# First normalisation moved over the batch border, another form for the variance addition, an output product moved into the last batch

## The edit

The first normalisation for batch b+2 is loaded and reduced in the last slots of batch b (load 22 and 23, statistics 26 to 29, the GpSimd part 30) and applied in slots 0 to 3 of batch b+1. The first batch keeps the old places for batch 1 (`X_FIRST`), and batch 30 in zero-based numbers (`nearly`) is written out, as it has nothing to load. The variance addition becomes `max(var + EPS, var)` with `scalar_tensor_tensor`, for both normalisations. The output product (L) of the last batch but one, which followed the last batch's slots, takes the places in the last batch where the groups K0, Q0, V0 and V1 of a next batch would stand, and its rows are stored there.

```diff
-X_STATS = (3, 3, 4, 4)
-X_RSTD = 5
-X_APPLY = (6, 6, 7, 7)
-X_LOAD = (0, 0, 1, 1)
+X_STATS = (26, 27, 28, 29)
+X_RSTD = 30
+X_APPLY = (0, 1, 2, 3)
+X_LOAD = (22, 22, 23, 23)
+X_FIRST = dict(load=(0, 0, 1, 1), stats=(3, 3, 4, 4), rstd=5, apply=(6, 6, 7, 7))
...
+LAST_STORE = {25: 0, 27: 1, 29: 2, 31: 3}
+INSTEAD = {("K", 0, 1): ("L", 0, -1), ("Q", 0, 1): ("L", 1, -1), ("V", 0, 1): ("L", 2, -1), ("V", 1, 1): ("L", 3, -1)}
...
-AFTER = tuple(zip([("L", n, -2) for n in range(TB)] + [("G", i, -1) for i in range(CB)]
-                  + [("L", n, -1) for n in range(TB)], (0, 1, 2, 0, 3, 4, 3, 4, 1, 2, 0, 1)))
-AFTER_HAD = ((0, ("G", 1, -2)), (1, ("G", 0, -2)), (2, ("G", 3, -2)))
+AFTER = tuple(zip([("G", i, -1) for i in range(CB)] + [("L", n, -1) for n in range(TB)], (1, 2, 0, 3, 4, 1, 2, 0)))
+AFTER_HAD = ((0, ("L", 3, -2)), (1, ("L", 1, -2)), (2, ("L", 2, -2)))
...
     for place, g in enumerate(ORDER):
+        g = INSTEAD.get(g, g) if last else g
...
+                        if X_LOAD[t] == n and not nearly and not last:
+                            load_x(b + 2, t)
                     if n in STORE and not first and not second:
                         store_row(b - 2, STORE[n])
+                    if n in LAST_STORE and last:
+                        store_row(b - 1, LAST_STORE[n])
...
             after = straight(AFTER, AFTER_HAD)
-            for part in after[:4 * TB]:
-                piece(*part, BATCH)
             for n in range(HEADS * TB, HEADS * (TB - 1) + TB + WEIGH_LAG):
                 weigh(BATCH - 1, n)
             turn_out(BATCH - 1, PAIRS - 1)
-            for part in after[4 * TB:]:
+            for part in after:
                 piece(*part, BATCH)
...
-                            if not last and X_APPLY[t] == n:
+                            if not last and (X_FIRST["apply"] if first else X_APPLY)[t] == n:
                                 ln_apply(0, b + 1, hn, t)
...
-                nc.vector.tensor_scalar(ln[n]["var"][:], ln[n]["mv"][:, :, 1], EPS, None, ALU.add).then_inc(var_done[n], 1)
+                nc.vector.scalar_tensor_tensor(ln[n]["var"][:], ln[n]["mv"][:, :, 1], EPS, ln[n]["mv"][:, :, 1],
+                                               ALU.add, ALU.max).then_inc(var_done[n], 1)
...
-                        if not last:
-                            ln_x(b + 1, n)
+                        if first:
+                            ln_x(b + 1, n, X_FIRST["stats"])
+                        if not nearly and not last:
+                            ln_x(b + 2, n, X_STATS)
...
-                    if n == X_RSTD and not last:
+                    if n == X_FIRST["rstd"] and first:
                         rstd(0, b + 1)
+                    if n == X_RSTD and not nearly and not last:
+                        rstd(0, b + 2)
```

More of the change, by code:

```diff
@@ L363, in store_row, with batch @@
                 sp.dma_start(out_rows[b, :, n], res[:, n]).then_inc(res_free[n], 16)
-            def batch(b, first=False, second=False, last=False):
+            def batch(b, first=False, second=False, nearly=False, last=False):
                 for n in range(HEADS * TB):
@@ L369, in batch @@
                     for t in range(TB):
-                        if X_LOAD[t] == n and not last:
-                            if first and t == 0:
+                        if first and X_FIRST["load"][t] == n:
+                            if t == 0:
                                 sp.wait_ge(psum_ready["A"], TB)
                             load_x(b + 1, t)
+                        if X_LOAD[t] == n and not nearly and not last:
+                            load_x(b + 2, t)
                     if n in STORE and not first and not second:
                         store_row(b - 2, STORE[n])
+                    if n in LAST_STORE and last:
+                        store_row(b - 1, LAST_STORE[n])
                     if not first:
@@ L391, in _ @@
             batch(1, second=True)
-            with sp.Fori(2, BATCH - 1) as b:
+            with sp.Fori(2, BATCH - 2) as b:
                 batch(b)
+            batch(BATCH - 2, nearly=True)
             batch(BATCH - 1, last=True)
-            for b in (BATCH - 2, BATCH - 1):
-                for n in range(TB):
-                    store_row(b, n)
+            for n in range(TB):
+                store_row(BATCH - 1, n)
             for n in range(TB):
@@ L536, in _ @@
             batch(1, second=True)
-            with pe.Fori(2, BATCH - 1) as b:
+            with pe.Fori(2, BATCH - 2) as b:
                 batch(b)
+            batch(BATCH - 2, nearly=True)
             batch(BATCH - 1, last=True)
             after = straight(AFTER, AFTER_HAD)
-            for part in after[:4 * TB]:
-                piece(*part, BATCH)
             for n in range(HEADS * TB, HEADS * (TB - 1) + TB + WEIGH_LAG):
@@ L681, in _ @@
             batch(1, second=True)
-            with act.Fori(2, BATCH - 1) as b:
+            with act.Fori(2, BATCH - 2) as b:
                 batch(b)
+            batch(BATCH - 2, nearly=True)
             batch(BATCH - 1, last=True)
@@ L855, in ln_x1, with ln_x @@
                             ln_moments(1, b)
-            def ln_x(b, n):
+            def ln_x(b, n, stats):
                 for t in range(TB):
-                    if X_STATS[t] == n:
+                    if stats[t] == n:
                         dve.wait_ge(x_loaded[t], 16 * (b + 1))
@@ L913, in _ @@
             batch(1, second=True)
-            with dve.Fori(2, BATCH - 1) as b:
+            with dve.Fori(2, BATCH - 2) as b:
                 batch(b)
+            batch(BATCH - 2, nearly=True)
             batch(BATCH - 1, last=True)
             after = straight(AFTER, AFTER_HAD)
-            for part in after[:4 * TB]:
-                group_lo(*part, BATCH)
             for n in range(HEADS * TB, TB * (HEADS - 1) + WEIGH_LAG + 1):
@@ L978, in pt_lo_part, with batch @@
                                         ALU.subtract).then_inc(pt_done, 1)
-            def batch(b, first=False, last=False):
+            def batch(b, first=False, nearly=False, last=False):
                 for n in range(HEADS * TB):
@@ L1014, in _ @@
             batch(1)
-            with pool.Fori(2, BATCH - 1) as b:
+            with pool.Fori(2, BATCH - 2) as b:
                 batch(b)
+            batch(BATCH - 2, nearly=True)
             batch(BATCH - 1, last=True)
```

## The program it belongs to

```python
# x (32, 512, 512), adj (512, 512)
h = jnp.maximum(_layernorm(x, axis=-1), 0.0)
q, k, v = (h @ W + b for each of Wq/bq, Wk/bk, Wv/bv), in 8 heads of 64
scores = einsum('bihd,bjhd->bhij', q, k) / sqrt(64) + where(adj == 0, -1e9, 0)
x = x + einsum('bhij,bjhd->bihd', softmax(scores), v)
h = jnp.maximum(_layernorm(x, axis=-1), 0.0)
x = x + norm_adj @ (h @ weight) + bias      # norm_adj = adj * dis[:, None] * dis[None, :]
```

## Baseline

| what | value |
|---|---|
| median of 3 runs | 3065.16 us (3064.89 to 3065.59) |
| the profiled execution's own time | 3066.38 us |
| its span | 3064.6 us |
| TensorE busy | 2918.8 us (95%) |
| VectorE busy | 2580.1 us (84%) |
| ScalarE busy | 2236.8 us (73%) |
| GpSimd busy | 1907.2 us (62%) |
| mean granted clock | 0.991 |

### One profiled run, no edit

How to read it: one execution, slowest core, us unless ns; L and a number is a source line. 1 busy time by engine, 2 the same in 40 slices (tenths; PEclk the granted TensorE clock), 3 DMA queues, 4 the chain that set the end, 5 groups by cost and what they waited for, 6 DMA issues and landing times.

```text
span 3064.6 us, 59230 instructions
## 1 busy us (share of the span) xinstructions
PE 2918.8 (95%) x16400; PEld 2511.2 (82%) x16400; DVE 2580.1 (84%) x5490; ACT 2236.8 (73%) x4113; POOL 1907.2 (62%) x1127
## 2 busy tenths in 40 slices
PE   6899999999999999999999999999999999999996
PEld 4788888888888888888888888888888888888885
DVE  5888888888888888888888888888888888888883
ACT  4777776877777877767777768777778777677772
POOL 1566666666656666666666666666666666566663
PEclk8999999999999999999999999999999999999998
DMA  5555655655655555555556556555555555555552
GB/s 165 132 131 152 157 140 141 153 142 151 157 137 151 138 153 149 148 140 151 136 153 157 139 142 156 138 151 154 137 149 143 151 151 149 140 150 138 154 144 58
DMA packets 374709, 442.59 MB, mean 144 GB/s; under 512 B 44176, under 2 KB 306320, under 8 KB 374672
## 3 DMA queue, kind: packets, MB, share of 16 engines
q1 hardware_dynamic: 374672, 442.15, 56.5%
HBM read 72.88 MB, written 33.55 MB: 35 GB/s over the span
## 4 chain that ended last, share of the span: by engine, by line
PE 63%; DVE 17%; issue 9%; ACT 8%; DMA 1%; POOL 1%; DVEq 1%; SPq 0%; ACTq 0%; POOLq 0%
PE group_bank L407 38%; PE score_bank L463 11%; PE o_bank L487 10%; DVE stats L803 4%; DVE blocks L760 3%; ACT acc L616 2%; DVE score_bank L750 2%; DVE res L717 2%; PE group_bank L451 2%; DVE acc L790 2%; PE o_bank L497 2%; DVE osum L768 1%; ACT QS L570 1%; ACT H L622 1%; ACT score_bank L591 1%
## 5 line engine op out<-in xcount | busy, mean ns | idle before, releaser
L976 POOL TENSOR_TENSOR PTLO<-PTLO,PTHI 128x1024 fp32r<-128x1024 f32 x512 | 1229.2, 2401 | 953.5 <-ACT PTHI L598 950.6
L591 ACT ACTIVATE score_bank<-score_bank,nmin 128x512 f32<-128x512 f32 x1024 | 678.9, 663 | 532.3 <-DVE nmin L750 522.3
L750 DVE CUSTOM_DVE_ANT_0 score_bank<-score_bank,mask 128x512 f32<-128x512 f32 x1024 | 709.5, 693 | 257.6 <-PE score_bank L463 249.8
L760 DVE STREAM_TRANSPOSE blocks<-score_bank 128x512 f32<-128x512 f32 x1024 | 728.0, 711 | 102.1 <-ACT score_bank L591 98.1
L463 PE MATMUL score_bank<-KS,QS 128*128 128x512 f32 x2048 | 662.6, 405 | 73.3 <-DVE blocks L760 61.5
L487 PE MATMUL o_bank<-PTHI,VS 128*128 128x256 f32 x2048 | 546.9, 289 | 21.7 <-POOL PTLO L976 18.7
L598 ACT CAST PTHI<-PTLO 128x1024 fp32r<-128x1024 f32 x512 | 537.7, 1050 | 25.6 <-DMA PTLO<-blocks 12.5
L487 PE MATMUL o_bank<-PTLO,VS 128*128 128x256 f32 x2048 | 532.0, 282 | 0.0
L487 PEld LDWEIGHTS o_bank<-PTHI,VS 128*128 128x128 f32 x2048 | 388.3, 190 | 70.4 <-POOL PTLO L976 27.5
L487 PEld LDWEIGHTS o_bank<-PTLO,VS 128*128 128x128 f32 x2048 | 387.5, 189 | 32.3
L407 PEld LDWEIGHTS group_bank<-WV,hT 128*128 128x128 f32 x3072 | 387.6, 189 | 16.6
(11 more groups left out here) (70 smaller groups left out, 3449.4 us busy)
## 6 DMA issues: line engine op xcount, KB each, us to landing
PTLO<-blocks SPq DMA_DIRECT2D x2048, 128.0 KB, 2.7
KS<-KS SPq DMA_DIRECT2D x256, 256.0 KB, 3.7
hn<-in_x_dram SPq DMA_DIRECT2D x128, 256.0 KB, 4.0
acc<-in_x_dram SPq DMA_DIRECT2D x128, 256.0 KB, 2.8
out_dram<-res SPq DMA_DIRECT2D x128, 256.0 KB, 2.7
blocks<-in_L_gnn_Wk_dram SPq DMA_DIRECT2D x1, 1024.0 KB, 7.6
res<-in_L_gnn_Wq_dram SPq DMA_DIRECT2D x1, 1024.0 KB, 10.1
acc<-in_adj_dram SPq DMA_DIRECT2D x1, 1024.0 KB, 10.7
```

The costliest lines, as they stand in the source:

```text
L591: nc.scalar.activation(scores[:], scores[:], ACT.Exp, scale=-1.0, bias=nmin[:, h, i:i + 1], accum_out=sums[:, h, i:i + 1]).then_inc(exp_do ...
L750: nc.vector.tensor_tensor_reduce(scores[:], scores[:], mask[:, i], 1.0, 3.4e38, ALU.add, ALU.min, nmin[:, h, i:i + 1]).then_inc(masked, 1)
L760: nc.vector.transpose(to[:, :, :, i % 2], score_bank[score_place(m)][:].rearrange("p (j c b) -> p b j c", j=TB, b=4)).then_inc(turned, 1)
L976: nc.gpsimd.tensor_tensor(PTLO[:, k % 4], PTLO[:, k % 4].bitcast(F32), PTHI[:, k % 2].rearrange("p m q r -> p q m r").bitcast(F32), ALU.su ...
```

## Forecast, written ahead of the run

TensorE was taken to bound the middle, idling 2.54 us a batch around the border: 1.9 back less 0.5 lost, 1.4 us times 30, is 42 us. With 8 us at the end, 3065 - 42 - 8 = 3015 us, range 2994 to 3042.

## Timing with the edit

Faster: a run takes 2.7% less time than it did.

The changed kernel takes 2982.76 us (median, 2979.36 to 2984.27), the kernel before 3065.38 us in the same comparison: a ratio of 0.9728, 95% interval 0.9711 to 0.9745, or 82.6 us less.

The account below looks back on a forecast made before the run.

Parts of the forecast that it names:

- VectorE holds TensorE back at the border, and moving its work helps: First stretch at the batch border: VectorE, busy 17.45 of 18 us, holds TensorE, idle 1.96 us there; the first normalisation's work leaves.
- 1.9 us a batch come back: Batch border: of TensorE's 2.54 us of idle a batch, 1.9 us were expected back.
- 0.5 us a batch are lost where the statistics arrive: Last fifth of a batch: some 3.3 us more VectorE work nearly fills it, causing new TensorE waits of perhaps half a microsecond.
- The new form of the variance addition doesn't wait for GpSimd: Batch border: the old form waits for GpSimd's subtraction, the new one does not, freeing up to about 1.2 us of VectorE.
- ScalarE's applications hold TensorE back behind the border: Second stretch, behind the border: ScalarE, busy 17.71 of 18 us, holds TensorE, idle 0.58 us; four applications (about 3 us) move.
- 8 us at the end: Kernel's end: batch 31's output product, 13.21 us, fills 7.2 us of TensorE idle in the last batch; 8 us saved.

## Afterwards

### Why the prediction was wrong

The kernel was forecast at 3015 us, 50 less than before, and took 2982.8 us, 82.6 less. The step that failed is the size of what the batch border gives back: 1.9 us a batch in the forecast, 3.0 us as measured.

The main cause of the 82.6 us is that moving the first normalisation's statistics away from the batch border took VectorE off the critical path there. With the first normalisation moved alone, everything else as before, the kernel took 2988.1 us, 77.4 us less. Two parts of it were measured by themselves. The four statistics are a load: put back as idle work into the changed kernel they cost 35.6 us. The small addition behind them was a wait: in the kernel before it lasted 1.34 us, until GpSimd's 2.39 us subtraction ended, in each of 29 batches, and with only this addition and its neighbour taken from VectorE the kernel took 3034.9 us, 31.4 us less. A batch is 32 slots; slots 7 to 12, where the border's waits are, lost 3.0 us: taking the wait away gave back 1.0 of it, and the four idle statistics brought back 1.2. The remaining 0.8 us was not measured apart. The aggregate and the other small operations that moved as well (0.38 us and less each) are the likely part of it; the two runs also start from different kernels, so their prices need not add up.

Point by point:

- **VectorE holds TensorE back at the border, and moving its work helps: right.** The direction and the place were forecast, and both experiments on VectorE's time bear them out.
- **1.9 us a batch come back: the failed step in the size.** Slots 7 to 12 became 3.0 us shorter (their sum, from start to start, fell from 20.8 to 17.8 us). The prediction took TensorE's recorded idle, 2.54 us a batch, for the whole loss and most of it as the gain. The recorded idle of these slots did fall by about 2.05 us, close to the 1.9 forecast, but the time fell by 3.0. A wait that the profile records as 1.08 us cost 1.24 us between the starts of the matmuls, and the two matmuls behind it took 0.1 us longer to the next start; there were about five such gaps a batch before and one after. So recorded idle was the wrong measure, and the range, which ended at 2994 us, was cut too short by it.
- **0.5 us a batch are lost where the statistics arrive: right in kind, a little large.** Slots 26 to 30, which received them, grew by 0.36 us together, though TensorE was recorded as busy for 17.99 of 18 us there: scores began 0.25 us late, behind a VectorE transpose. The net came to 2.67 us in 29 periods (77.5 us), where 1.4 us in 30 (42 us) had been forecast. That error, most of it from the 1.9 us, put the time outside the range.
- **The new form of the variance addition doesn't wait for GpSimd: wrong.** With that form alone the kernel took 3065.95 us (ratio 1.0001), and the addition took 1.33 us and ended 0.02 us after GpSimd's subtraction. The rule in the Trainium skill's page "SBUF — State Buffer", section "Who interferes with whom", says that a VectorE instruction with two SBUF inputs contends with a GpSimd instruction that reads SBUF, that `tensor_scalar` can contend with GpSimd in its two-port modes, and that whichever comes second is blocked until the first ends. The trace agrees: 1.34 us in the old form, and 1.33 in the new one, which reads the variances twice, as two inputs. What took the wait away was the place: there the addition begins 0.74 us after a subtraction ended, and with the old form moved there it took 0.17 us. That the wait went as forecast was luck, as the reason given for it was wrong.
- **ScalarE's applications hold TensorE back behind the border: wrong, and worth nothing.** Put back into slots 6 and 7 of the changed kernel they left it at 2983.6 us. In the stretch where ScalarE was busy 17.71 of 18 us TensorE had one wait, of 0.51 us, and it ended with VectorE's addition of the attention output; it is still 0.45 us in the changed kernel. And the applications ran ahead of that full stretch, where ScalarE had time (14.24 of 18 us with them).
- **8 us at the end: 4 to 6 us.** The moved output product alone gave 3.9 us (ratio 0.9986, 0.9976 to 0.9995), and in the changed kernel the last batch and what follows it took 132.0 us instead of 138.4 (with nothing changed in that part but the form of the addition, another trace has 137.3, so the end is known to about 1 us). The product did fill idle time of TensorE. But the last weighing, which had stood behind the 13.21 us of that product, now waited for GpSimd's last subtraction (the row below), which itself began 84.5 us behind the last batch's start and no longer 81.3. The granted clock was 0.50 around this weighing, and its matmuls began 0.21 us apart, where they had begun 0.12 us apart before.

```profile
2937.38 0.58 PE L495 MATMUL o_bank<-PTHI,VS 128*128 128x256 f32 x1 [2.19 <-POOL PTLO L986]
```

### What to carry to other kernels

Measure a stretch in distances between starts of the same instruction, not in recorded idle: with overlapping matmuls several short waits cost more than they show, here 2.67 us against 1.97. Of a full engine ask what waits for it: with VectorE at 17.45 of 18 us, moving its work was worth 77 us; with ScalarE at 17.71 of 18 behind it, the one wait of TensorE there was for VectorE, and moving ScalarE's applications was worth nothing. A tiny VectorE instruction between SBUF tiles can last as long as a GpSimd instruction that is under way; move it in time or to GpSimd, and test a new form by itself before counting on it.

### What the runs showed of the hardware

- The wait for GpSimd hit both `tensor_scalar` (1.34 us) and `scalar_tensor_tensor` with two SBUF inputs (1.33 us) on 128x4 elements, which take 0.17 and 0.16 us otherwise. In the kernel before, the addition ended 24 to 26 ns after the subtraction in each of the 29 batches where it was long. The aggregate ran within the same subtraction in the 0.38 us that it also takes elsewhere. In the kernel after, statistics, masks and transposes that began within such a subtraction took 0.69, 0.70 and 0.71 us, and as much outside it.
- The wait depends on phase, and so does its absence: in the changed kernel one addition with the new form, behind the last batch, still lasts 0.70 us beside a GpSimd addition:

```profile
2943.81 4.92 POOL L975 TENSOR_TENSOR res<-acc,b_rows 128x512 f32<-128x512 f32 x4 [5.26 <-issue]
...
2946.83 0.70 DVE L820 SCALAR_TENSOR_TENSOR var<-mv 128x4 f32<-128x4 f32 x1
```
